# A four-layer graph network on one core: gathers staged in the histogram stage, paired column sums in the attention pass, and a PSUM copy moved to VectorE in the X3 pass

### What is the reference?

```python
h = relu(layernorm(x));  x = x + gcn(h)        # W0, degree norm, self loop, PReLU
h = relu(layernorm(x));  x = x + weighted(h)   # segment_sum(edge_weight * h[src], dst) @ W1.T + b1
h = relu(layernorm(x));  x = x + gat(h)        # 4 heads, softmax over in-edges and self loop,
                                               # batch norm over nodes, relu(out + h)
h = relu(layernorm(x));  x = x + mlp(h)        # edge MLP 256-256, segment_sum over dest, @ W_n2
```

### Which lines change?

Three stages are edited.

- Histogram and first layer: the histogram stage gathers `x` for three groups ahead instead of four, and in addition the `dst` rows of every fourth group (4, 8, ..., 48; `NX` = 12 groups, 48 indirect DMAs) into twelve buffers of its own, which the sync queue stores to a DRAM table `XD`. In the first layer the `dst` rows of these groups come back by one plain DMA each, and GpSimd gathers them no more; it gathers the rows of group 3 itself.
- Attention: messages `M` and own terms `U` have four buffers instead of two and are made a group ahead. The mask of last rows (`lastc`), which was the stationary side of the column sums, is multiplied into the reciprocal, so that kept rows are masked. VectorE adds the rows and the squares of tile pairs into `SM`, and two matmuls of 256 columns by a column of ones stand where eight of 128 stood. The own-term matmuls of the next group, which stood at the group's start, go between the carry matmuls.
- X3: VectorE copies the turned rows of the first of the two dense groups of a step out of PSUM, at the start of its step; ScalarE keeps the second.

```diff
 # phase_hist
@@ gpsimd
-        for g in range(4):
+        for g in range(3):
             gate(kp, pool, kp.s_first_idx, g + 1)
             gather_rows(pool, kp.Xs[g], a["x"], kp.irs[g], kp.s_gathered[g])
             gather_rows(pool, kp.Xd[g], a["x"], kp.ird[g], kp.s_gathered[g])
+        for j in range(NX):
+            gather_rows(pool, D[j], a["x"], kp.dsti[:, 4 * (j + 1) * GT:(4 * (j + 1) + 1) * GT], s_dg[j])
@@ sync
+        def keep(j):
+            sp.wait_ge(s_dg[j], 16 * GT)
+            sp.dma_start(slot_rows(T["XD"], j), D[j][:, :, :]).then_inc(s_ds, 16)
+
+        for j in range(NX - 2):
+            keep(j)
         sp.wait_ge(s_d, 19)
         sp.dma_start(T["R"][0:MAIN, :].rearrange("(p r) c -> p r c", p=128), RT[:, 0:NF, :]).then_inc(s_st, 16)
         sp.dma_start(T["R"][MAIN:N, :], RT[0:TAIL, NF, :]).then_inc(s_st, 16)
+        for j in range(NX - 2, NX):
+            keep(j)
         sp.wait_ge(s_st, 32)
+        sp.wait_ge(s_ds, 16 * NX)
 # phase_first
@@ sync, in load(t, u), after the loads of x
+            if u == 0 and there(t, NGE) and not before(t, 4):
+                gate(kp, sp, e_x1, t - 3)
+                sp.dma_start(Xd[0][:, :, :], T["XD"].rearrange("(k p) d -> p k d", p=RW)[:, bass.ds(t - 4, GT), :]).then_inc(s_own, 16)
@@ gpsimd
             gather_rows(pool, Rd[u], T["R"], irs[u], s_rows[u])
             if not before(t, 4):
                 gate(kp, pool, e_m, (t - 3) * GT)
+            if not before(t, 3):
                 gather_rows(pool, Xs[u], a["x"], irs[u], s_rows[u])
+            if u and not before(t, 4):
                 gate(kp, pool, e_x1, t - 3)
+            if u and not before(t, 3):
                 gather_rows(pool, Xd[u], a["x"], ird[u], s_rows[u])
@@ vector, in stats(t, u)
+            if u == 0 and not before(t, 4):
+                dve.wait_ge(s_own, landed(t - 4, 0, 4))
 # phase_attend
-    M = [sb(f"m{i}", [RW, GT, MW]) for i in range(2)]
-    U = [sb(f"u{i}", [RW, GT, MW]) for i in range(2)]
+    M = [sb(f"m{i}", [RW, GT, MW]) for i in range(4)]
+    U = [sb(f"u{i}", [RW, GT, MW]) for i in range(4)]
+    SM = [sb(f"sm{i}", [RW, 2, 2, 128]) for i in range(2)]
@@ vector, in body(t, u), for g = t - 2
                 dve.reciprocal(rec[:, :, :], den[:, :, :]).then_inc(s_fr, 1)
                 dve.wait_ge(s_fr, g + 1)
+                dve.tensor_tensor(rec[:, :, :], rec[:, :, :],
+                                  kp.lastc[:, bass.ds(g * GT, GT)].unsqueeze(2).to_broadcast([RW, GT, H]), ALU.mult).then_inc(s_mk, 1)
+                dve.wait_ge(s_mk, g + 1)
...
+            weigh(t + 1, (u + 1) % 4)
+            g, s = t - 4, u
+            if there(g, NGE):
+                dve.wait_ge(s_sq, g + 1)
+                if not before(g, 2):
+                    dve.wait_ge(s_n, g - 1)
+                dve.tensor_tensor(SM[s % 2][:, :, 0, :], kp.rows(g)[:, 0:2, :], kp.rows(g)[:, 2:4, :], ALU.add)
+                dve.tensor_tensor(SM[s % 2][:, :, 1, :], OQ[s][:, 0:2, :], OQ[s][:, 2:4, :], ALU.add).then_inc(s_ad, 1)
@@ tensor
-            for q in qs:
-                k = g * GT + q
-                pe.matmul(psN[0:1, 0:128], kp.lastc[:, k:k + 1], kp.rows(g)[:, q, :], start=k == 0, stop=k == NT - 1)
-                ins = pe.matmul(psN[0:1, 512:640], kp.lastc[:, k:k + 1], OQ[s][:, q, :], start=k == 0, stop=k == NT - 1)
+            if b == 0:
+                pe.wait_ge(s_ad, g + 1)
+            ins = pe.matmul(psN[0:1, 0:256], kp.ones[0:RW, 0:1], SM[s % 2][:, b, :, :].rearrange("p w d -> p (w d)"), start=g == 0 and b == 0, stop=g == NGE - 1 and b == 1)
...
+        def own(g, s, b):
             if there(g, NGE):
-                pe.wait_ge(s_u, g + 1)
-                if not before(g, 2):
-                    pe.wait_ge(s_o, g - 1)
...
+                if b == 0:
+                    pe.wait_ge(s_u, g + 1)
+                    if not before(g, 2):
+                        pe.wait_ge(s_o, g - 1)
+                pe.matmul(psO[s % 2][0:RW, 512 * b:512 * b + 2 * MW], kp.ident[0:RW, 0:RW],
+                          U[s][:, 2 * b:2 * b + 2, :].rearrange("p q w -> p (q w)"), start=True, stop=False, skip_group_check=True)
...
-                norms(gn, sn, (q,))
-
-        straight(NGE, 5, body)
+                if q % 2 == 0:
+                    norms(gn, sn, q // 2)
+                else:
+                    own(t, u, q // 2)
+
+        straight(NGE, 6, body)
 # phase_x3
@@ vector
+        def turned(g, s):
+            if there(g, XG):
+                dve.wait_ge(s_t, g + 1)
+                if not before(g, 2):
+                    dve.wait_ge(s_o, g - 1)
+                dve.tensor_copy(feat(HTb[s % 2], g), featps(psT[s % 2], g)).then_inc(s_hd, 1)
+
         def body(t, u):
             g2, u2 = t - 2, (u - 2) % 4
+            turned(2 * (t - 1), 2 * ((u - 1) % 4))
@@ scalar, in body(t, u)
             for h in range(2):
-                turned(2 * (t - 1) + h, 2 * u1 + h)
+                if h == 1:
+                    turned(2 * (t - 1) + h, 2 * u1 + h)
```

More of the change, by code:

```diff
@@ L39 @@
 NGE = NT // GT
+NX = (NGE - 1) // 4
 SLOTS = NT * RW
@@ L215, in __init__ @@
         self.s_first_idx = m.sem("first_idx")
+        self.s_own = m.ring("own_gathered", NX)
         self.gathered = [0] * 4
@@ L507, in phase_hist @@
                                                   sem("root"), sem("rtable_stored"))
+    D = [sb(f"d{j}", [RW, GT, 128]) for j in range(NX)]
+    s_dg, s_ds = kp.s_own, sem("own_stored")
     block = m.ctx.enter_context(nc.Block())
@@ L660, in phase_first @@
         sem("e_prelu"), sem("e_back"), sem("e_x1"))
-    e_s1 = m.ring("e_x1_stored", 2)
+    e_s1, s_own = m.ring("e_x1_stored", 2), sem("own_loaded")
     gathered, _ = kp.counts(3 * GT, 0)
+    kp.gathered[0] -= 16 * GT * NX
     block = m.ctx.enter_context(nc.Block())
@@ L680, in rowps, with complete @@
         return b[0:p, 0:n * 128].rearrange("p (n d) -> p n d", n=n)
+    def complete(t, u):
+        if u:
+            return landed(t, u, 4, 3 * GT)
+        return landed(t, 0, 4, 2 * GT) + 16 * GT
     @block.sync
@@ L743, in indices @@
             if there(g, NGE) and not before(g, 4):
-                dve.wait_ge(s_rows[s], landed(g - 4, s, 4, 3 * GT) + gathered[s])
+                dve.wait_ge(s_rows[s], complete(g - 4, s) + gathered[s])
                 dve.tensor_copy(irs[s][:, :], kp.srci[:, bass.ds(g * GT, GT)])
@@ L760, in stats @@
                         dve.bn_stats(st[r][0:p, XD * h + q, :], X[2 * u + h][0:p, q, :])
-            dve.wait_ge(s_rows[u], landed(t, u, 4, 3 * GT) + gathered[u])
+            dve.wait_ge(s_rows[u], complete(t, u) + gathered[u])
+            if u == 0 and not before(t, 4):
+                dve.wait_ge(s_own, landed(t - 4, 0, 4))
             for w, x in enumerate((Xs[u], Xd[u])):
@@ L1716, in phase_attend @@
     OQ = [sb(f"oq{i}", [RW, GT, 128]) for i in range(4)]
+    SM = [sb(f"sm{i}", [RW, 2, 2, 128]) for i in range(2)]
     row = sb("row", [1, 256])
     psO = [m.ps(f"o{i}", [128, 1024]) for i in range(2)]
-    psN = m.ps("norm", [128, 1024])
+    psN = m.ps("norm", [128, 512])
     psC = m.ps("norm_columns", [128, 512])
@@ L1725, in phase_attend @@
                                               sem("norm_sums"), sem("sums_out"))
+    s_mk, s_ad = sem("masked"), sem("added")
     s_nr, s_nc = sem("norm_row"), sem("norm_columns")
@@ L1758, in _, with weigh @@
     def _(dve):
[L1759 to L1767, removed]
+        def weigh(g, s):
+            if there(g, NGE):
+                cols = bass.ds(g * GT, GT)
+                dve.wait_ge(s_ge[s], landed(g, s, 4))
+                dve.wait_ge(s_gd[s], landed(g, s, 4))
+                if not before(g, 4):
+                    dve.wait_ge(s_co, (g - 3) * GT)
+                for dst, src, p, done in ((M[s], Ge[s], sx.P, s_m), (U[s], Gd[s], sx.PS, s_u)):
                     dve.tensor_tensor(dst[:, :, 0:128].rearrange("p q (h c) -> p q h c", h=H),
@@ L1771, in body @@
                     dve.tensor_copy(dst[:, :, 128:MW], p[:, cols, :]).then_inc(done, 1)
+        weigh(0, 0)
+        def body(t, u):
             g, s = t - 2, (u - 2) % 4
@@ L1787, in body @@
                 ins.then_inc(s_o, 1)
-        steps(dve, NGE, 3, 3, body)
+            weigh(t + 1, (u + 1) % 4)
+            g, s = t - 4, u
+            if there(g, NGE):
+                dve.wait_ge(s_sq, g + 1)
[3 more added lines that the diff above has]
+                dve.tensor_tensor(SM[s % 2][:, :, 1, :], OQ[s][:, 0:2, :], OQ[s][:, 2:4, :], ALU.add).then_inc(s_ad, 1)
+        steps(dve, NGE, 5, 3, body)
         dve.wait_ge(s_n, NGE)
-        dve.tensor_copy(row[:, :].rearrange("p (w d) -> p w d", w=2), psN[0:1, :].rearrange("p (w d) -> p w d", w=2)[:, :, 0:128]).then_inc(s_nr, 1)
+        dve.tensor_copy(row[:, :], psN[0:1, 0:256]).then_inc(s_nr, 1)
         dve.wait_ge(s_nc, 1)
@@ L1796, in _, with carry @@
     def _(act):
-        def carry(g, r, q):
+        def carry(g, s, q):
             if not there(g, NGE):
                 return
```

(73 more changed lines are left out.)

### What did one profiled run look like?

The page is one execution under the profiler, slowest core; times in us unless marked ns, Lnnn a source line. Parts: engine busy times, 40 slices in busy tenths (PEclk is TensorE's granted clock), DMA queues, the critical chain, the costliest instruction groups (busy, mean ns, idle before and its releaser), DMA issues. The chain is left out here.

```text
span 2886.2 us, 53025 instructions
## 1 busy us (share of the span) xinstructions
PE 2158.4 (75%) x11615; PEld 1499.1 (52%) x11615; DVE 1877.8 (65%) x8597; ACT 1788.4 (62%) x4580; POOL 1433.2 (50%) x1442
## 2 busy tenths in 40 slices
PE   3376666666664888858885899666663999999996
PEld 1154444444443677747785566433332666666663
DVE  8786767676674777758886455477775555555552
ACT  0097777777774788859994233499994444444442
POOL 5277777777774666537771000000002466666663
PEclk9898888898987999979996899899996999999998
DMA  1155555555553566646662443299997222223320
GB/s 37 40 176 159 167 159 172 154 175 154 176 157 106 141 170 172 166 132 186 198 201 62 130 114 109 68 302 307 303 308 209 64 72 72 78 81 81 78 74 24
DMA packets 443512, 413.60 MB, mean 143 GB/s; under 512 B 54123, under 2 KB 339902, under 8 KB 443338
## 3 DMA queue, kind: packets, MB, share of 16 engines
q1 hardware_dynamic: 379146, 337.34, 38.5%
q0 software_dynamic: 64192, 74.09, 10.1%
HBM read 233.85 MB, written 181.23 MB: 144 GB/s over the span
## 5 line engine op out<-in xcount | busy, mean ns | idle before, releaser
L1979 POOL DMA_INDIRECT x_bx<-t_X,k_bslot x2 | 2.0, 1016 | 646.6 <-DMA t_X<-k_S 646.2
L2238 POOL DMA_INDIRECT out_dram<-mlp_ou,mlp_iro x200 | 200.2, 1001 | 186.4 <-issue 185.8
L474 POOL DMA_INDIRECT second_xs<-t_X,second_irs x200 | 200.1, 1000 | 128.9 <-issue 50.8
L474 POOL DMA_INDIRECT first_rd<-t_R,a_irs x200 | 200.7, 1004 | 108.7 <-issue 60.3
L474 POOL DMA_INDIRECT a_xd<-in_x_dram,a_ird x200 | 213.4, 1067 | 66.4 <-issue 59.7
L2231 POOL DMA_INDIRECT mlp_xs<-t_X,mlp_irs x200 | 202.1, 1010 | 77.7 <-issue 59.7
L474 POOL DMA_INDIRECT a_xs<-in_x_dram,a_irs x200 | 206.4, 1032 | 60.9 <-issue 60.6
L474 POOL DMA_INDIRECT project_xs<-t_X,project_irs x200 | 200.7, 1003 | 63.8 <-issue 59.8
L2291 DVE TENSOR_TENSOR mlp_v<-mlp_ps_r,mlp_b 126x512 f32<-126x512 f32 x50 | 34.6, 692 | 238.7 <-ACT mlp_y L2350 235.4
L2393 PE MATMUL mlp_ps_e<-mlp_h,mlp_we 128*128 128x504 f32 x400 | 188.2, 594 | 1.2 <-ACT mlp_h L2372 1.2
L2405 PE MATMUL mlp_ps_m<-mlp_e,mlp_wn 128*128 128x504 f32 x400 | 185.3, 586 | 0.0
(11 more groups left out here) (394 smaller groups left out, 7127.5 us busy)
## 6 DMA issues: line engine op xcount, KB each, us to landing
t_X<-first_x SPq DMA_DIRECT2D x194, 256.0 KB, 3.3
first_x<-in_x_dram SPq DMA_DIRECT2D x97, 256.0 KB, 4.2
project_x<-t_X SPq DMA_DIRECT2D x97, 256.0 KB, 3.2
x_x<-t_X SPq DMA_DIRECT2D x97, 256.0 KB, 4.2
t_X<-x_x SPq DMA_DIRECT2D x97, 256.0 KB, 4.5
out_dram<-x_ou SPq DMA_DIRECT2D x97, 256.0 KB, 4.7
t_G<-second_g SPq DMA_DIRECT2D x50, 267.8 KB
t_X<-first_xo SPq DMA_DIRECT2D x50, 252.0 KB
```

The source lines that it names most:

```text
L474: pool.indirect_dma_start(dst[:, q, :], None, table, bass.IndirectOffsetOnAxis(ap=idx[:, q:q + 1], axis=0)).then_inc(s_rows, 16)
L2238: pool.indirect_dma_start(out, bass.IndirectOffsetOnAxis(ap=iro[s][:, q:q + 1], axis=0), OU[s][:, q, :], None, bounds_check=N - 1, oob_is_ ...
```

### What were the times without the change?

| | |
|---|---|
| time, median of 3 runs | 2882.89 us (2882.42 to 2883.62) |
| the profiled execution's own time | 2887.68 us |
| its span | 2886.2 us |
| granted TensorE clock, mean over the span | 0.915 |
| busy share: TensorE matmul, VectorE, ScalarE, GpSimd | 75%, 65%, 62%, 50% |
| data moved by DMA | 413.60 MB, 143 GB/s in the mean |

### What happened to the run time?

New time over old: 0.9735, so faster.

The changed kernel takes 2807.5 us (median of 4 runs, 2802.4 to 2811.0) against 2883.3 us before: a ratio of 0.9735, 95% interval 0.9718 to 0.9752, or some 76 us. The forecast was 2816 us.

The account below looks back on a forecast made before the run. Each edited stage has its own limit: GpSimd in the first layer, TensorE in attention, ScalarE (capped by DMA) in X3. Net -37, -25 and -10 us sum to -72; a little kept back gives 2816 us, range 2795 to 2850.

Parts of the forecast that it names:

- First layer: First-layer stage: GpSimd bounds it at 1.325 us a gather; 48 gathers leave, 8 come in, -53 us.
- Histogram: Histogram stage: takes 40 more gathers in GpSimd's idle time, ending near 139 us; stage ends some 16 us later.
- Attention: Attention stage: TensorE full; moving own terms into link gaps takes 0.85 us, group 4.67 to 4.15 us, -25 us.
- X3: X3 pass: one of ScalarE's 16 instructions a step moves to VectorE; DMA share 0.94 caps the gain, -10 us.
- what was given back: Attention group: VectorE's longer step and own terms' wait for the previous output return some of the 0.85 us.
- The forecast group of 4.15 us: Attention stage: expected time of one group after the change, from 4.67 us; 50 x 0.5 = -25 us.
- kept back: Whole kernel: a little of the -72 us sum withheld for VectorE's in-order waits, giving 2816 us.

### Why was the prediction right, and in which steps it was not?

The main cause of the measured gain is work taken off the engine that set the pace of its stage: 40 gathers that GpSimd now issues in the histogram stage, where it stood idle, instead of in the first layer (42.7 us net over the two stages), and column sums in the attention stage that take TensorE half the time (36.4 us). The third part, X3, gave 1.6 us by the traces.

**First layer: right, and the size nearly so.** The step was that GpSimd bounds the stage at 1.325 us a gather, so that 40 gathers fewer are 53 us. The stage lost 59.8 us. From its first gather to the start of its last, GpSimd needed 758 us before and 701 after, 57 us less: the 53, and the other 4 from one wait of 5.8 us near the start of the stage before the change, in which GpSimd stood until VectorE had done with a buffer and which the changed kernel does not show. The kernel with the staged gathers alone took 2838.3 us against 2883.4, with nothing else changed, which shows that this part stands by itself.

**Histogram: right.** That stage was to end 16 us later, since 40 more gathers fill GpSimd's idle time and run past VectorE's end; it ended 17.1 us later in the changed kernel's trace, and 11.5 us later in two other traces with the same stage (the last section), so that the size came out this near partly by luck. That gathers are slower beside VectorE's one-hot tiles was in the sum: 1.27 us each, 1.00 once VectorE is done with them. The Trainium skill, SBUF — State Buffer, section Who interferes with whom, says that GpSimd and a VectorE operation in a two-port mode exclude each other for the whole instruction; the trace agrees in that a gather takes 0.27 us longer beside the one-hot operations, but it does not show in which mode VectorE runs these.

**Attention: the forecast gain came, from a step that was wrong.** The step said that smaller column sums would shorten the carry links (a link is the time from one carry matmul to the next) little, and that moving the own terms into the gaps between them would take 0.85 us from each group. Its first half holds: a link takes 0.94 us with an empty gap, against 0.95 with the eight sums. The second half does not. With the own terms put back at the start of their group and the sums paired, the kernel took 2804.5 us and the stage 205.7 us, no worse than the 209.3 to 211.3 us of the three traces with the changed attention code. With the own terms moved and the sums left as eight matmuls, the stage took 243.8 us, against 245.8 before. So the pairing gave the time and the move did not. In both kernels the messages were made a group ahead; pairing without that was not tried.

A group's start is itself a gap in the chain, in which ScalarE copies the carry. Before the change it held 0.53 us of sums (from 1703.98 in these rows) and 0.99 us of own terms (from 1704.51), and the link took 1.94 us:

```profile
1703.56 0.49 PE L1852 MATMUL attend_ps_o<-attend_m,k_S 126*126 126x132 f32 x2
1703.98 0.38 PE L1833 MATMUL attend_ps_norm<-k_S,k_lastc 126*1 126x128 f32 x2
...
1704.51 1.16 PE L1846 MATMUL attend_ps_o<-attend_u,k_ident 126*126 126x264 f32 x4
1705.50 0.39 PE L1852 MATMUL attend_ps_o<-attend_m,k_S 126*126 126x132 f32 x2
```

Pairing the sums halves them and leaves two of four gaps empty; the own terms then fit at the old place with a link of 1.22 us. What I missed is that a matmul held the chain up not by where it stood but by sharing a gap. The same can be said of the whole engine: TensorE was busy for 120.00 of 120 us before the change and 119.84 with the move alone, and in a full engine only work taken out gives time. For the kernel before, these runs do not tell the two readings apart; once the sums are paired it is the chain that holds, since TensorE then waits 0.45 us for ScalarE in an empty gap.

The size, -25 us against -36.4, was off in the links and not in what was given back. The forecast group of 4.15 us was four links of 0.95 us and some 0.35 us given back to VectorE's longer step and to the own terms' wait for the previous output. The changed kernel shows that wait, in one gap of each group:

```profile
1649.80 0.49 PE L1898 MATMUL attend_ps_o<-attend_m,k_S 126*126 126x132 f32 x2
1650.12 0.61 PE L1888 MATMUL attend_ps_o<-attend_u,k_ident 126*126 126x264 f32 x2
1650.74 0.46 PE L1898 MATMUL attend_ps_o<-attend_m,k_S 126*126 126x132 f32 x2
...
1651.65 0.49 PE L1898 MATMUL attend_ps_o<-attend_m,k_S 126*126 126x132 f32 x2
1652.45 0.68 PE L1888 MATMUL attend_ps_o<-attend_u,k_ident 126*126 126x264 f32 x2 [0.31 <-DVE k_S L1822]
1652.97 0.39 PE L1898 MATMUL attend_ps_o<-attend_m,k_S 126*126 126x132 f32 x2
```

With half the own terms in the gap the link takes 0.94 us without the wait and 1.32 with it: the wait costs 0.38 us a group, about what was put down. The other links are shorter than 0.95 us: 0.91 and 0.84 with the paired sums. The group takes 4.01 us, and 50 times the difference from 4.15 is 7 of the 11.4 us; 1 more is rounding (0.52 us a group was put down as 0.5), and the rest lies outside the steady groups. With the own terms at the start of their group there is no such wait, and the group takes 3.91 us.

**X3: wrong.** The step was that one of ScalarE's 16 instructions of a step moves to an engine that has room, capped by a DMA share of 0.94 at half of 6%. ScalarE's busy time in 240 us did fall from 237 to 224 us, but the stage went from 372.1 to 370.6 us, and with X3 put back alone the kernel took 2808.3 us against 2807.5. VectorE had room in its sum but not at the place where the copy stood: behind five operations of its queue, so that TensorE's product came late (it waited 55.8 us in 240 for the copy). ScalarE, which needs the product, waited 16.5 us for it, against 2.9 before: the 13.6 us of work that it had shed came back as waiting. With the copy alone moved behind the two sums the kernel took 2789.9 us and X3 355.0 us; that shows the order to be the cause and not the transfers, which were at 307 GB/s and then went to 317. The Trainium skill, PSUM — Partial Sum Buffer, section Engine vs sequencer instructions, says that VectorE's and ScalarE's queues are strictly first in, first out; the trace agrees, with a copy whose source had been ready for some 4 us and that started after the five.

**The total.** 2816 us was forecast and 2807.5 measured. By the traces X3 fell 8 us short, histogram stage, first layer and attention together gave 17 us more than was put down, and the other stages cost 2: a loss of 78.5 us against a sum of 72, of which 5 had been kept back. By the medians of the runs it was 76 us. That the total came within 9 us is in part luck, since X3's miss and attention's went opposite ways.

### What carries over to other kernels?

Where a chain passes between two engines, look at what stands in each of its gaps: work that fits beside the chain is free (here up to 0.6 us of matmuls in a link of 0.94 us), and work that shares a full gap with other work is paid for. Moving it into a gap that also holds other work gave 2 us here; taking half of the other work out gave 36 to 40. An operation that moves to a less busy engine needs an early place in that engine's order too (here it gave 1.6 us behind five operations that it did not need, and 17 us ahead of them); place it as soon as its input is ready, and check which engine waits for it. An engine that issues gathers back to back is sped up by moving gathers into a stage where it stands idle, even if that stage grows by a part of them.

### What did the runs show that I had not expected?

In the histogram stage VectorE's one-hot tiles and GpSimd's gathers hinder each other, and which of the two gives way differs between traces of the same stage code. In the trace of the changed kernel the gathers give way (busy us, mean ns of one, between 40 and 110 us):

```profile
L580 DVE TENSOR_SCALAR hist_b<-hist_ir,hist_rk 126x391 f16<-126x391 f16 x179 | 56.6, 316 | 0.0
...
L476 POOL DMA_INDIRECT hist_d<-in_x_dram,k_dsti x27 | 34.3, 1271 | 8.2 <-issue 8.2
```

In the trace of the kernel with the staged gathers alone, whose histogram stage is the same, VectorE does:

```profile
L580 DVE TENSOR_SCALAR hist_b<-hist_ir,hist_rk 126x391 f16<-126x391 f16 x160 | 57.2, 358 | 0.0
...
L476 POOL DMA_INDIRECT hist_d<-in_x_dram,k_dsti x36 | 36.5, 1015 | 11.0 <-issue 11.0
```

There the gathers take 1.02 us and about every third large one-hot operation 0.45 us instead of 0.31; VectorE ends 9 us later (131.6 against 122.8 us) but the stage 5.6 us earlier, because the gathers end it. The kernel with X3 put back ran like this too, the other three like the first. In the kernel before, which has no gathers after 80 us, VectorE ends at 122.8 us as well, so that VectorE is held up in the second pattern alone. There is one trace of each kernel, so it is open whether the kernel or the single execution sets which of the two comes; it may be part of the spread of 7 to 17 us between runs of one kernel here.
